# Start-up of an attention kernel: the order of the fill stores, the arithmetic of the reciprocal root, and who copies the identities

**Trace summary.** How to read it: one execution, slowest core, us unless ns; L and a number is a source line. 1 busy time by engine, 2 the same in 40 slices (tenths; PEclk the granted TensorE clock), 3 DMA queues, 4 the chain that set the end, 5 groups by cost and what they waited for, 6 DMA issues and landing times.

```text
span 448.6 us, 15134 instructions
## 1 busy us (share of the span) xinstructions
PE 411.5 (92%) x5006; PEld 173.5 (39%) x5006; DVE 397.9 (89%) x634; ACT 374.9 (84%) x813; POOL 314.6 (70%) x405
## 2 busy tenths in 40 slices
PE   3686898999999999999999999999999999999994
PEld 1243343343434343434344343434343434344332
DVE  4999989999999999999999999999999999999532
ACT  3788578998888889888988888888898989889881
POOL 5799784777877777777777788877777777732442
PEclk9997589999999999999999999999999999999997
DMA  7960421324142424223241424142424124130000
GB/s 206 288 194 6 143 82 59 112 71 143 49 133 75 142 71 134 71 92 105 73 134 64 141 69 119 59 141 71 141 71 132 58 86 129 55 104 14 10 18 23
DMA packets 69177, 43.60 MB, mean 97 GB/s; under 512 B 3731, under 2 KB 65686, under 8 KB 69142
## 3 DMA queue, kind: packets, MB, share of 16 engines
q1 hardware_dynamic: 68614, 42.88, 31.4%
q10 hardware_dynamic: 528, 0.26, 0.2%
HBM read 21.89 MB, written 17.30 MB: 87 GB/s over the span
## 4 chain that ended last, share of the span: by engine, by line
PE 74%; ACT 8%; DVE 7%; issue 5%; DMA 3%; SPq 2%; ACTq 0%
PE ps_values L1087 27%; PE ps_cols L1056 22%; PE ps_side L1112 7%; ACT probs L660 6%; PE ps_side L1117 4%; PE ps_side L1129 4%; PE ps_side L1157 4%; DVE maxima L895 3%; PE ps_side L1151 3%; DMA xg<-in_L_attn_x 2%; PE ps_side L1122 1%; DVE largest L799 1%; DVE stats L764 1%; PE ps_rows L1030 1%; PE ps_side L1160 1%
## 5 line engine op out<-in xcount | busy, mean ns | idle before, releaser
L895 DVE TENSOR_REDUCE maxima<-ps_rows 128x4 f16<-128x1024 f32 x256 | 304.8, 1225 | 17.2 <-PE ps_rows L1030 16.6
L660 ACT ACTIVATE probs<-ps_cols 128x512 f32<-128x512 f32 x512 | 277.8, 597 | 29.0 <-PE ps_cols L1056 23.2
L1087 PE MATMUL ps_values<-probs,v_pad 128*32 128x256 f32 x2048 | 166.7, 393 | 2.2 <-ACT valuesT L707 1.1
L1056 PE MATMUL ps_cols<-q_stack,k_stack 32*128 32x256 f16 x1024 | 131.9, 275 | 8.6 <-ACT probs L660 1.5
L1030 PE MATMUL ps_rows<-k_stack,q_stack 32*128 32x256 f16 x1024 | 130.5, 279 | 2.9 <-DVE maxima L895 2.9
L1056 PEld LDWEIGHTS ps_cols<-q_stack,k_stack 32*128 32x128 f16 x1024 | 44.4, 92 | 96.4 <-ACT probs L660 52.9
L568 POOL TENSOR_SCALAR x_magic<-x_magic 128x256 f32<-128x256 f32 x32 | 12.9, 405 | 72.8 <-issue 36.9
L1087 PEld LDWEIGHTS ps_values<-probs,v_pad 128*32 128x32 f32 x2048 | 43.0, 108 | 51.4 <-issue 50.7
L1030 PEld LDWEIGHTS ps_rows<-k_stack,q_stack 32*128 32x128 f16 x1024 | 43.2, 93 | 7.2 <-DVE maxima L895 4.7
L515 POOL TENSOR_TENSOR turned<-turned,table 128x512 f32<-128x512 f32 x32 | 40.7, 1271 | 6.9 <-ACT turned L678 6.6
L678 ACT ACTIVATE turned<-ps_side,bias_cols 128x256 f32<-128x256 f32 x64 | 30.2, 472 | 15.8 <-PE ps_side L1112 14.7
(11 more groups left out here) (103 smaller groups left out, 435.0 us busy)
## 6 DMA issues: line engine op xcount, KB each, us to landing
q_stack<-scratch_q SPq DMA_DIRECT2D x32, 256.0 KB, 3.3
k_stack<-scratch_k SPq DMA_DIRECT2D x32, 256.0 KB, 3.9
scratch_q<-parts SPq DMA_DIRECT2D x16, 256.0 KB, 2.5
scratch_k<-parts SPq DMA_DIRECT2D x16, 256.0 KB, 2.5
out<-result SPq DMA_DIRECT2D x32, 128.0 KB, 1.8
xc<-xnT SPq DMA_DIRECT2D x14, 256.0 KB, 2.4
scratch_q<-parts SPq DMA_DIRECT2D x16, 128.0 KB, 2.2
scratch_k<-parts SPq DMA_DIRECT2D x16, 128.0 KB, 2.2
```

Source lines behind the costliest of these rows:

```text
L660: nc.scalar.activation(probs[:, h % 8, :], ps_cols[:, h % 2, :], ACT.Exp, scale=SCALE)\
L895: v.tensor_reduce(to, ps_rows[u % 2][:], AX.X, ALU.max, negate=True).then_inc(rows_reduced, 1)
L1056: ins = mm(ps_cols[:, j, kt * SEQ:(kt + 1) * SEQ], k_stack[rows, buf, t, kt * P:(kt + 1) * P], q_stack[rows, buf, t, :], start=True, stop= ...
L1087: ins = mm(ps_values[32 * j:32 * j + 32, g * SEQ:(g + 1) * SEQ], v_pad[:, buf, kt, h, :], probs[:, h % 8, kt * SEQ:(kt + 1) * SEQ], start= ...
```

**Starting point.**

- median of 3 runs: 450.36 us (450.26 to 450.38)
- the profiled execution, its time: 450.38 us
- its span: 448.6 us
- TensorE busy: 411.5 us (92%)
- VectorE busy: 397.9 us (89%)
- ScalarE busy: 374.9 us (84%)
- GpSimd busy: 314.6 us (70%)
- mean granted clock of TensorE, share of full speed: 0.971

**Task.**

```
xn = (x - mean(x)) / sqrt(var(x) + 1e-5)            # x: 32 x 256 x 128
q, k = rope(xn @ Wq.T + bq), rope(xn @ Wk.T + bk)
v = xn @ Wv.T + bv                                  # 16 heads of 8
attn = softmax(q @ k.T / sqrt(8)) @ v               # per batch and head
x8, w8 = fp8(xn * scale_x), fp8(Wf * scale_w)       # scale = min(448 / max|.|, 448)
out = x + (attn @ Wo.T + bo) + bf16(x8 @ w8.T / (scale_x * scale_w) + bf)
```

**Modification.** Four edits. The stores of `fill` are issued ahead of the loads of the last two groups of rows, not behind them. The reciprocal root is computed by one correction step on the reciprocal of ScalarE's root, r' = r (1.5 - 0.5 r r s), in place of r' = 0.5/root + 0.5 root/s. The two 16-bit copies of the identity are made by VectorE, ahead of the statistics of tiles 4-15, and not by GpSimd. One of the eight partial maxima of `xnT`, number 2, is taken one slot later.

```diff
-LARGEST_OF = {(-2, 3): 2, (-2, 7): 3, (0, 1): 4, (0, 3): 5, (0, 5): 6, (1, 0): 7}
+LARGEST_OF = {(-2, 4): 2, (-2, 7): 3, (0, 1): 4, (0, 3): 5, (0, 5): 6, (1, 0): 7}
...
             load_rows(sp, 2)
-            for group in (3, 4):
-                load_rows(sp, group)
             sp.wait_ge(fill_ready, 1)
             for c in range(2):
                 for r in range(2):
                     sp.dma_start(scratch[c][r][:, :, 3, :], fill[:, c, :].rearrange("p (two w) -> p two w", two=2))\
                       .then_inc(fill_stored, 16)
+            for group in (3, 4):
+                load_rows(sp, group)
...
             normalise(0)
-            pool.wait_ge(ident_loaded, 16)
-            g.tensor_scalar(ident16[:], ident, 1.0, 1.0, ALU.mult, ALU.mult)
-            g.tensor_scalar(identb[:], ident, 1.0, 1.0, ALU.mult, ALU.mult)
             pool.wait_ge(waves_loaded, 16)
...
-                over_spread, over_root = (ps_values[:, 32 * i:32 * i + n] for i in range(2))
-                half = inverse[:, 0:n]
-                dve.wait_ge(variance_ready, group + 1)
-                begin(v.reciprocal(over_spread, spread[:, tiles]))
+                first, square, part, factor = (ps_values[:, 32 * i:32 * i + n] for i in range(4))
                 dve.wait_ge(root_ready, group + 1)
-                step(v.reciprocal(over_root, root[:, tiles]))
-                step(v.scalar_tensor_tensor(half, over_spread, 0.5, root[:, tiles], ALU.mult, ALU.mult))
+                v.reciprocal(first, root[:, tiles])
+                step(v.reciprocal(inverse[:, 0:n], root[:, tiles]))
+                step(v.tensor_tensor(square, first, inverse[:, 0:n], ALU.mult))
+                step(v.tensor_tensor(part, square, spread[:, tiles], ALU.mult))
+                step(v.tensor_scalar(factor, part, -0.5, 1.5, ALU.mult, ALU.add))
                 dve.wait_ge(mean_ready, group + 1)
-                v.scalar_tensor_tensor(rstd[:, tiles], over_root, 0.5, half, ALU.mult, ALU.add).then_inc(rstd_ready, 1)
+                v.tensor_tensor(rstd[:, tiles], factor, inverse[:, 0:n], ALU.mult).then_inc(rstd_ready, 1)
...
              .then_inc(bias_cols_ready, 1)
+            dve.wait_ge(ident_loaded, 16)
+            v.tensor_copy(ident16[:], ident)
+            v.tensor_copy(identb[:], ident)
             take_stats(4, 16)
```

**Predicted.** VectorE bounds the kernel until about 44.5 us, TensorE from about 60 us. Stores 1.8, root 0.9 and another 0.2 sum to 2.9 us, less 0.2 us of slack: 453.0 us, range 451.1 to 454.8.

**After the run.** New time over old: 1.0073, so slower.

| | before | after |
|---|---|---|
| median (lowest to highest), 6 runs each | 450.31 us (450.10 to 450.64) | 453.68 us (451.89 to 454.34) |
| ratio, 95% interval | | 1.0073 (1.0053 to 1.0091) |
| the profiled execution, its time and span | 450.38, 448.6 us | 453.21, 451.4 us |
| VectorE busy | 397.9 us | 398.7 us |
| TensorE busy | 411.5 us | 411.1 us |

The kernel became 3.4 us slower. The two profiled executions differ by 2.8 us only: that of the kernel after ran at a mean granted clock of 0.977, that of the kernel before at 0.971. Three runs of the experiments (457.98 and 457.00 us, and 456.73 us of the kernel before) were in a slower state, which the ratios leave out and the medians do not. No engine has much more work, so the loss is waiting.

What follows compares the result with a forecast made beforehand.

Steps and rivals of the forecast that it cites:

- the main term: Start-up loads: four fill stores, 0.5 MB, go ahead of the load landing at 17.77 us; VectorE waits 1.8 us.
- The stores cost 1.8 us of VectorE's time: Start-up loads: 0.5 MB of stores at 290 GB/s delays the rows landing at 17.77 us by 1.8 us.
- The earlier store of q buys nothing, since k is stored at 25.30 us: Before the scores: first rotated q is stored earlier, but scores need k too, so the gain is off the path.
- The reverse risk I named: Lead-in: fill's landing gates the first stacks, k load comes 2 to 4 us sooner; about 449 us; faster 0.08.
- The new root costs 0.45 us in each of the two long groups: VectorE's reciprocal root for 24 tiles: six instructions for four end 0.45 us later; two groups on the path, 0.9 us.
- 0.9 of that form: The new reciprocal root's whole cost: two groups of 24 tiles on the path, 0.9 us together.
- The groups of 4 and 12 tiles are covered by waits for rows: First two groups' reciprocal roots on VectorE: waits for rows hide the longer form, so no cost was counted.
- The partial maximum may cost up to 0.3 us, the identity copies nothing: VectorE start-up: the moved maximum may idle it up to 0.3 us (0.2 in the sum); copies fit waits, nothing.
- 0.2 us of slack after 44 us: Between 44 and 60 us, where SyncE and DMA stand on the path: slack takes 0.2 us off the loss.

**Why the prediction was right, and which terms were off.**

**What sets the time here.** The main cause of the loss is one late load. The 0.5 MB of fill stores went ahead of the load of tiles 32-47 while the DMA engines were full, and VectorE took up tile 32 at 20.10 us and not at 17.80 us. With the stores alone moved ahead the kernel took 452.52 us against 450.44, 2.1 us of the 3.4 us in all. Between runs at about the same mean clock of TensorE ("at equal clock" below) that is 2.1, 2.5 and 3.2 us more at three levels of that clock. With the stores one load further back, behind tiles 32-47 and ahead of tiles 48-63, tile 32 was back at 17.77 us and no loss could be measured (ratio 1.0015, interval 0.9992 to 1.0039). The rest comes from the longer reciprocal root: with all edits but the order of the stores the kernel took 452.16 us against 450.44.

**The delay, station by station.** These figures are from the two profiles. Tile 32 is taken up 2.30 us late. 0.46 us is given back at once: in the kernel before VectorE's `spread` of tiles 16-39 was held up by GpSimd and took 0.64 us, and now it comes after GpSimd's product and takes 0.18 us:

```profile
23.51 0.18 DVE L771 TENSOR_SCALAR spread<-moments 128x24 f32<-128x24 f32 x1
```

The root of tiles 16-39 adds 0.37 us and that of tiles 40-63 0.6 us, TensorE's transposes between them, longer at the lower level of its clock, 0.44 us, and 0.5 us is given back when the k stack is loaded. But for 0.1 us that makes the 2.7 us by which the k stack lands later.

**The forecast** was 453.0 us with a range of 451.1 to 454.8; 453.68 was measured. The direction was right, and so was the mechanism of the main term. The root of the first two groups was left out with a wrong reason, and that this did not show is luck.

**"The stores cost 1.8 us of VectorE's time": mechanism right, size low.** The landing moved by 2.31 us in the profile of the change, and by 2.51 with the stores alone moved. I had divided 0.5 MB by the 290 GB/s of the row loads, as if only those bytes came ahead of the load. The rate did hold: from 5 us to the landing the engines moved 289 GB/s before, 288 after and 287 with the stores alone moved. But that makes about 0.65 MB more before the landing in the kernel after, and about 0.7 MB with the stores alone moved, where the stores are 0.52 MB. So other transfers too were served ahead of it; no run shows which. Nor does a run part the wait for the bytes from SyncE's later issue of the load (12.48 and 7.44 us); the full engines speak for the bytes, as the load was issued 5.0 us later and landed only 2.3 us later.

**"The earlier store of q buys nothing, since k is stored at 25.30 us": right.** The first q was stored at 20.39 us and not 23.53, k at 25.74 us, still right behind GpSimd's cut. With the stores between the two last loads q went out 3.6 us sooner than before and the time did not fall. The reverse risk I named, about 449 us, rested on k coming sooner, which it did not.

**"The new root costs 0.45 us in each of the two long groups": low.** From the end of ScalarE's root to the end of rstd (the reciprocal root) the kernel with the new root in the last two groups took 1.39 us (24.37 to 25.76) where the kernel before took 0.78 (24.36 to 25.14), so 0.6 us a group: dependent instructions of 0.19 us start 0.22 us apart, and I had added bare durations. In the change itself the group of tiles 16-39 did cost only 0.45 us more than with the stores alone moved (1.34 us from 26.01, against 0.89 from 26.30), since ScalarE's root had long been there. With the new root in the last two groups alone the kernel took 1.1 us more at equal clock.

**"The groups of 4 and 12 tiles are covered by waits for rows": wrong as put.** I looked at VectorE's waits alone. The first group's rstd also frees ScalarE, whose first copy of a projection (`turned`) moved from 10.96 to 11.40 us, and through it TensorE and GpSimd. With the new root in all four groups and the old order of stores the kernel took 452.48 us against 450.44, 1.9 us more at equal clock, where I had forecast 0.9 of that form. With it in the first two groups alone rstd of tiles 16-39 ended 0.45 us later (25.59 and 25.14 us). The time was 0.4 to 0.6 us more at equal clock, though the ratio by itself (0.9997, interval 0.9973 to 1.0021) does not show it, so the size of this cost at the end is not settled.

**Why that miss did no harm.** In the whole change this cost is nearly hidden: the rows land later anyhow, and VectorE waited 1.84 us for them where with the stores alone moved it waited 3.12 us. Against the kernel before, rstd of tiles 16-39 ended 2.05 us later with the stores alone moved (27.19 us), 1.10 us later with the new root alone (26.24 us), and with both 2.21 us later (27.35 us) and not 3.15. In the end times the parts make 3.8 to 4.1 us of medians against 3.4 measured, a gap that the scatter of the runs does not let one call shown.

**"The partial maximum may cost up to 0.3 us, the identity copies nothing":** all edits but the order of the stores took 1.9 to 2.0 us more at equal clock, the new root alone 1.9, so neither shows.

**"0.2 us of slack after 44 us": low.** VectorE's row maxima for batch 0 end 3.2 us later (47.67 and 44.49 us), the k stack lands 2.7 us later, because that load took 2.64 us and not 3.15. Half a microsecond was given back there.

**What to carry to other kernels.**

In a start-up in which the DMA engines are full, order the transfers by when their first user will wait: 0.5 MB cost over 2 us ahead of one load and nothing measurable ahead of the next. When an early small step is lengthened, follow every engine that it releases and not only the one that runs it, for the engine with a wait in hand may not be the one on the path. Costs found one at a time need not add up: a new wait swallows delays that end before it. And when two profiles are compared station by station, look whether TensorE ran at the same clock in both: here 0.44 us of the difference lay there.

**What the runs showed of the hardware.**

**VectorE held up by GpSimd.** The small `spread` instruction of VectorE took 0.18 us in the kernel after, but 0.64 us before and 0.93 us with the new root in the first groups, each of these two ending 0.03 to 0.04 us after a product of GpSimd that was under way. The Trainium skill, SBUF — State Buffer, section "SBUF: two separate sides", says that GpSimd shares a pair of ports with those VectorE instructions that run in a 2-port perf mode or have two SBUF inputs, as an exclusive lock, held for the whole instruction. These ends at the same moment agree; that `spread`, which has one input, ran in such a mode no run shows by itself. So a delay can pass from GpSimd to VectorE with no semaphore between them, and the chain of waits books it as VectorE's own time.

**A clock edge that wanders.** In the kernel before and in that with the stores between the loads, TensorE's schedule up to 29.5 us is the same within 0.02 us, and TensorE is busy 4.56 us of the stretch 25 to 30 us. But the same four transposes took 0.66 us at 29.58 us in the one and 1.12 us at 29.57 us in the other, though the granted clock is shown as 1.00 up to 35 us in the kernel before. First the kernel before, then the kernel with the stores between:

```profile
29.58 0.66 PE L991 MATMUL ps_cols<-table,xn 128*128 128x128 f32 x4
30.36 0.71 PE L1117 MATMUL ps_side<-wvT,xnT 128*128 128x128 f32 x4
```
```profile
29.57 1.12 PE L991 MATMUL ps_cols<-table,xn 128*128 128x128 f32 x4
30.48 1.10 PE L1117 MATMUL ps_side<-wvT,xnT 128*128 128x128 f32 x4
```

Durations almost halve (1.12 to 0.66 us), as between the levels of 1.2 and 2.4 GHz. ScalarE's last root came at 30.76 and at 31.20 us in these two, and rstd of tiles 40-63 ended 0.44 us later (32.20 and 31.76 us), with nothing changed in the program there. The Trainium skill, TensorE: Matmul & The Clock Gate, section "What's actually happening", says that the throttled state is the default and that activity releases it; a rise after a busy stretch agrees. The rise came near 29.6 us in the kernel before and near 31.5 us with the stores between the loads; why it came later no run shows.

**The scatter of equal kernels.** In the kernel before TensorE's granted clock is 0.50 from 40 to 60 us and 0.96 over 60 to 65; with the stores between the loads, in an execution of 449.17 us, it is already 0.94 over 55 to 60. Runs of the kernel before at a mean clock of 0.977 to 0.978 were 0.9 us faster than those at 0.970 to 0.971 (449.81 and 450.75 us). A difference of 0.5 us between two small edits cannot be read from such medians without the clock beside them.
